# Residual scaled within the output additions; transformed x reloaded in halves; first stage reordered; half butterflies in twos

## The diff under test

- `add_first` multiplies the row tile of x by (1 + rstd) as it adds the first output block, and `add_last` adds minus mean times rstd; GpSimd's eight operations are gone.
- Transformed x comes back in two transfers, the first issued once the last scores are done.
- First stage: x tiles are loaded ahead of constants, the first weighing starts with the half of the features that VectorE itself evacuates, the diagonal tiles get eight places of their own, in `xtra`, and the matmuls of the first transform are spread, two in the middle of a projection and two behind it. Normalizations and transform additions of the later tiles shift by about one projection.
- In the last group, multiplication and transform go by quarters; the butterflies behind it are built quad by quad, two independent pairs at a time, and the first of them stand between those quarters.

```diff
-        diag_s = tmp[:, 2048:2560].bitcast(F32)
...
+        diag_s = xtra.bitcast(F32)
...
+        FORDER = [list(range(8, 16)) + list(range(0, 8)), list(range(16)), list(range(16))]
...
-        HALF = [("early", k, plan_pairs([(JORDER[k], 16 + JORDER[k])])) for k in range(8)]
-        READY = []
-        for k, j in enumerate(JORDER):
-            part = plan_pairs(late[k])
-            part += plan_pairs(([] if k < 8 else [(j, 16 + j)]) + [(32 + j, 48 + j)])
-            part += plan_pairs([(j, 32 + j), (16 + j, 48 + j)])
-            HALF.append(("quad", k, part))
-            READY.append(steps.n)
+        def in_twos(quads):
+
+            todo = []
+            for k in quads:
+                j = JORDER[k]
+                todo += [(p, k) for p in ([(j, 16 + j)] if k < 8 else []) + late[k] + ([] if k < 8 else [(j, 16 + j)])]
+                todo += [(p, k) for p in [(32 + j, 48 + j), (j, 32 + j), (16 + j, 48 + j)]]
+            alone = quads[0] == 0
+            while todo:
+                p, k = todo.pop(0)
+                two, touched = [p], set(p)
+                for i, (other, q) in enumerate(todo):
+                    if alone or q > k + 2:
+                        break
+                    if not touched & set(other):
+                        two.append(todo.pop(i)[0])
+                        break
+                    touched |= set(other)
+                alone = False
+                yield two, plan_pairs(two), [q for q in quads if all(q != x for y, x in todo)]
+
+        READY = [0] * 16
+        HALF = [[], []]
+        for phase in range(2):
+            quads = list(range(8 * phase, 8 * phase + 8))
+            over = set()
+            for tiles, plan, done in in_twos(quads):
+                new = [k for k in done if k not in over]
+                over |= set(new)
+                for k in new:
+                    READY[k] = steps.n
+                HALF[phase].append((tiles, plan, new))
...
+            load_x(2)
+            load_x(3)
+            for dst, src in ((vecs_s, vecs_d), (identf_s, identf_d), (ones_s, ones_d), (h128_s, h128_d)):
+                sy.dma_start(out=dst, in_=src).then_inc(d_const, 16)
             sy.dma_start(out=xtra.bitcast(F32), in_=loraA_d).then_inc(d_loraA, 16)
-            load_x(2)
-            for dst, src in ((vecs_s, vecs_d), (h128_s, h128_d), (identf_s, identf_d), (ones_s, ones_d)):
-                sy.dma_start(out=dst, in_=src).then_inc(d_const, 16)
-            load_x(3)
+            sy.wait_ge(d_w[0], 16)
+            load_x(4)
             load_ropes(0)
-            sy.wait_ge(d_w[0], 16)
-            for n in range(4, 8):
+            for n in range(5, 8):
...
+            sy.wait_ge(t_sc, 128)
+            sy.wait_ge(d_x1s, 64)
+            sy.dma_start(out=yq[:, 0:8192], in_=x1scr_d[:, 0:8192]).then_inc(d_x1l[0], 16)
             sy.wait_ge(t_av, 128)
-            sy.wait_ge(d_x1s, 64)
-            sy.dma_start(out=yq, in_=x1scr_d).then_inc(d_x1l, 16)
+            sy.dma_start(out=yq[:, 8192:16384], in_=x1scr_d[:, 8192:16384]).then_inc(d_x1l[1], 16)
...
+            gp.wait_ge(d_x["a2"], 16)
+            load(LOADS[0])
             gp.wait_ge(d_loraA, 16)
             gp.wait_ge(g_zero, 2)
             gp.tensor_copy(loraA_s.rearrange("p (d c) -> p d c", c=128)[:, :, 0:64],
                            xtra.bitcast(F32).rearrange("p (d c) -> p d c", c=64)).then_inc(g_lora, 1)
-            gp.wait_ge(d_x["a2"], 16)
-            load(LOADS[0])
+            gp.dma_start(out=lb[0:64, :], in_=loraB_d).then_inc(d_lora, 16)
...
-                if k == 28:
-                    for tt in range(8):
-                        gp.wait_ge(d_acc[tt], 16)
-                        gp.wait_ge(v_x2, 12)
-                        gp.tensor_scalar(acc_row(tt), acc_row(tt), stat(onep_s, tt), stat(nmr_s, tt),
-                                         op0=ALU.mult, op1=ALU.add).then_inc(g_acc, 1)
...
+                def transforms(part):
+                    for th, f in FT[part].get(u, []):
+                        first_transform(th, f)
+
+                project(u, lambda: transforms(0))
                 if u in turn_after:
                     turn(turn_after[u])
-                if 4 <= u < 12:
-                    first_transform(0, 2 * (u - 4))
-                    first_transform(0, 2 * (u - 4) + 1)
-                if 19 <= u < 23:
-                    for k in range(4):
-                        first_transform(1, 4 * (u - 19) + k)
+                transforms(1)
...
+                if n == NG - 1:
+                    t.wait_ge(a_sg, 3 * n + 3)
+                    t.wait_ge(v_sg, 4 * n + 4)
+                    t.wait_ge(v_g22, n + 1)
+                    product(t_g, bg["E"], n, "p4", raw_w("g", n, 3), xt4, False)
+                    product(t_g, bg["A"], n, "p3", s_g[:, 3072:4096], b22, False)
+                    return
...
+            last_transform(0)
+            g_close(NG - 1)
+            for j in range(1, 4):
+                last_transform(j)
...
-                    v.wait_ge(t_bc, n - 1)
-                v.tensor_scalar(diag_s[:, (n % 2) * 128:(n % 2) * 128 + 128], identf_s, rstd2(n), None,
+                if n == 0:
+                    v.wait_ge(g_lora, 1)
+                if n == 8:
+                    v.wait_ge(t_bc, 4)
...
+                if u == 5:
+                    for n in range(4, 8):
+                        diag(n)
                 if u == 6:
                     weigh(1, 0, 8)
...
             def add_first(k):
                 og, tt = divmod(k, 8)
                 v.wait_ge(t_o1, k + 1)
                 if og == 0:
-                    v.wait_ge(g_acc, tt + 1)
-                else:
-                    v.wait_ge(v_o1, k - 7)
-                v.tensor_add(acc_at(tt, og), acc_at(tt, og), pj[k % 2]).then_inc(v_o1, 1)
+                    v.wait_ge(d_acc[tt], 16)
+                v.scalar_tensor_tensor(acc_at(tt, og), acc_at(tt, og), stat(onep_s, tt), pj[k % 2],
+                                       op0=ALU.mult, op1=ALU.add).then_inc(v_o1, 1)
...
-                v.tensor_add(acc_at(tt, og), acc_at(tt, og), pj[k % 2]).then_inc(v_o2, 1)
+                v.scalar_tensor_tensor(acc_at(tt, og), pj[k % 2], stat(nmr_s, tt), acc_at(tt, og),
+                                       op0=ALU.add, op1=ALU.add).then_inc(v_o2, 1)
                 if k == 20:
-                    v.wait_ge(d_x1l, 16)
+                    v.wait_ge(d_x1l[0], 16)
                     block_sum(xt1, b12, b11, True, 0)
                 if k == 23:
+                    v.wait_ge(d_x1l[1], 16)
                     block_sum(xt2, b22, xt1, True, 2)
...
+            def left_part(part):
+                tiles, plan, done = part
+                for t in sum((list(p) for p in tiles), []):
+                    k = JORDER.index(t % 16)
+                    if t < 32 and k not in loaded:
+                        v.wait_ge(d_rl[k], 32)
+                        loaded.add(k)
+                half_pairs(plan, 0)
...
+                if n == NG:
+                    v.wait_ge(t_g, 7 * n - 1)
+                    v.wait_ge(a_sg, 3 * n - 1)
+                    v.tensor_add(bg["E"], bg["E"], s2g).then_inc(v_g21, 1)
+                    left_part(HALF[0][0])
+                    last_mul(1)
...
+                if n == NG:
+                    v.wait_ge(a_zh, 4 * NG - 2)
+                    left_part(HALF[0][1])
+                    last_mul(2)
+                    last_mul(3)
...
-            for kind, k, plan in HALF:
-                if kind == "early" or k >= 8:
-                    v.wait_ge(d_rl[k], 32)
-                if kind == "quad" and k == 0:
-                    v.wait_ge(a_zh, 4 * NG)
-                half_pairs(plan, 0)
-            for kind, k, plan in HALF[0:16]:
+            for part in HALF[0][2:] + HALF[1]:
+                left_part(part)
+            v.wait_ge(a_zh, 4 * NG)
+            for tiles, plan, done in HALF[0]:
                 half_pairs(plan, 1)
-                if kind == "quad":
+                for k in done:
...
+                if n == NG:
+                    last_transformed(0)
+                    s.wait_ge(v_g21, n)
+                    gate(n - 1, 1, 0, bg["E"], a_g21)
+                    last_transformed(1)
+                    s.wait_ge(t_g, 7 * n)
+                    gate(n - 1, 0, 1, bg["A"], a_g12)
+                    last_transformed(2)
+                    last_transformed(3)
```

More of the change, by code:

```diff
@@ L192, in build_nc @@
         d_x = {b: sem("d_x_" + b) for b in ("a0", "a1", "a2", "h0", "h1", "xv")}
-        d_x1s, d_x1l, d_acc, d_bs = sem("d_x1s"), sem("d_x1l"), [sem(f"d_acc{t}") for t in range(8)], sem("d_bs")
+        d_x1s, d_x1l, d_acc, d_bs = sem("d_x1s"), [sem("d_x1l0"), sem("d_x1l1")], [sem(f"d_acc{t}") for t in range(8)], sem("d_bs")
         d_sp = [sem("d_sp0"), sem("d_sp1")]
@@ L471, in v_of @@
             return sum(not is_rope(X) for X in range(U))
+        FT = [{}, {}]
```

(81 more changed lines are left out.)

105 lines of the change are left out of this document (52 added, 53 removed).

## The program it belongs to

```python
xn = layernorm(x)
x = x + attn(xn) + ffn(xn)

def attn(x):                       # 16 heads of 128, causal window of 512
    residual = x
    h = x * rsqrt(mean(x * x) + EPS) * norm_w
    Q, K, V = (h @ W.T + h @ A.T @ B.T / 16 for each of q, k, v)
    Q, K = rope(Q), rope(K)
    out = softmax(Q @ K.T / sqrt(128) + mask) @ V
    return residual + out @ wo.T + out @ oA.T @ oB.T / 16

def ffn(x):                        # hidden 2048, inner 8192
    x = fwht(x * SU_ug) / 64       # Walsh-Hadamard transform over 2048
    up   = x @ W_up.T   * (Wscale_up * 64)
    gate = x @ W_gate.T * (Wscale_gate * 64)
    z = fwht(silu(gate) * up * SU_dp) / 64      # over 8192
    return z @ W_down.T * (Wscale_dp * 64)
```

## Baseline

| what | before |
|---|---|
| median of three runs | 2039.74 us |
| profiled execution, its own time | 2039.13 us |
| span of the slowest core in it | 2037.6 us |
| TensorE busy | 1946.4 us (96%) |
| VectorE busy | 1291.2 us (63%) |
| ScalarE busy | 743.6 us (36%) |
| GpSimd busy | 154.5 us (8%) |
| TensorE busy in 48 to 107 us | 50.43 of 59 us, granted clock 0.91 |
| TensorE busy in 107 to 175 us | 56.08 of 68 us, granted clock 0.95 |
| TensorE busy in 645 to 700 us | 49.61 of 55 us, granted clock 0.94 |
| TensorE busy in 780 to 830 us | 44.17 of 50 us, DMA engines 1.04 busy |
| TensorE busy in 1605 to 1640 us | 16.83 of 35 us, granted clock 0.76 |

### Profiler output for the unedited kernel

One profiled execution on the slowest core, in us unless ns is written; L12 is line 12 of the kernel. 1 busy time (PEld: TensorE's weight loads), 2 busy tenths in 40 slices (PEclk: granted clock), 3 DMA queues, 4 the chain that ended last, 5 costly groups with the idle time before them and its releaser, 6 DMA issues.

```text
span 2037.6 us, 32201 instructions; the slowest of 8 cores (2027.6 to 2037.6 us)
## 1 busy us (share of the span) xinstructions
PE 1946.4 (96%) x10088; PEld 925.5 (45%) x10088; DVE 1291.2 (63%) x2602; ACT 743.6 (36%) x1340; POOL 154.5 (8%) x250
## 2 busy tenths in 40 slices
PE   4888999999998998999999999999999799999999
PEld 2443455555554553444444444444444344444444
DVE  6583774674765655566668766776686598492127
ACT  3663565665664550333333333333333300000000
POOL 2000000000002100000000000000000000110010
PEclk9899999999999999999999999999999999999999
DMA  9342743642536339997779877987775788747946
GB/s 251 80 110 63 154 85 68 120 94 58 117 76 178 87 68 268 186 179 153 145 145 200 177 148 147 212 169 148 147 149 119 184 190 154 222 158 151 243 150 222
DMA packets 76117, 304.43 MB, mean 149 GB/s; under 512 B 7920, under 2 KB 13424, under 8 KB 57520
## 3 DMA queue, kind: packets, MB, share of 16 engines
q0 software_dynamic: 35568, 193.21, 50.3%
q1 hardware_dynamic: 40384, 109.15, 16.0%
HBM read 399.07 MB, written 62.91 MB: 227 GB/s over the span
## 4 chain that ended last, share of the span: by engine, by line
PE 90%; DVE 3%; DMA 3%; issue 2%; ACT 1%; DVEq 0%; SPq 0%; ACTq 0%; POOLq 0%
PE sc L1011 30%; PE pj L877 12%; PE sc L1140 9%; PE tv L1011 8%; PE pj L869 8%; PE pj L1140 4%; PE tv L1140 4%; PE pj L957 4%; PE tv L904 2%; PE tv L914 2%; PE sc L892 1%; PE pj L1085 1%; DMA ao<-xs 1%; DMA war<-wsum 1%; PE pj L980 1%
## 5 line engine op out<-in xcount | busy, mean ns | idle before, releaser
L877 PE MATMUL pj<-hreg,war 128*128 128x512 bf16 x1280 | 291.3, 381 | 6.9 <-ACT tmp L1677 6.9
L877 PEld LDWEIGHTS pj<-hreg,war 128*128 128x128 bf16 x1280 | 122.6, 98 | 151.7 <-issue 10.6
L869 PE MATMUL pj<-war,hreg 128*128 128x512 bf16 x768 | 175.7, 382 | 0.6 <-ACT tmp L1677 0.5
L1011 PE MATMUL sc<-yq,war 128*128 128x512 bf16 x768 | 176.2, 379 | 0.0
L1708 ACT COPY tmp<-tv 128x640 bf16<-128x640 bf16 x128 | 88.7, 693 | 158.4 <-PE tv L904 153.3
L1291 DVE CUSTOM_DVE_ANT_0 sc<-sc,mx 128x640 f32<-128x640 f32 x128 | 106.2, 830 | 56.2 <-PE sc L894 52.8
L1011 PE MATMUL sc<-yq,mx 128*128 128x512 bf16 x512 | 120.9, 379 | 0.0
L1701 ACT ACTIVATE tmp<-sc,smax_s 128x640 bf16<-128x640 f32 x128 | 101.9, 796 | 46.8 <-DVE smax_s L1291 45.3
L1011 PEld LDWEIGHTS sc<-yq,war 128*128 128x128 bf16 x768 | 75.2, 98 | 90.6
L869 PEld LDWEIGHTS pj<-war,hreg 128*128 128x128 bf16 x768 | 73.9, 99 | 88.9 <-issue 4.9
L1792 ACT COPY ao<-sc 128x512 f32<-128x512 f32 x96 | 56.4, 587 | 154.3 <-PE sc L1011 154.3
(11 more groups left out here) (354 smaller groups left out, 3621.9 us busy)
## 6 DMA issues: line engine op xcount, KB each, us to landing
war<-wupT POOLq DMA_DIRECT2D x32, 1024.0 KB, 9.6
war<-wgT POOLq DMA_DIRECT2D x32, 1024.0 KB, 10.4
war<-wsum POOLq DMA_DIRECT2D x32, 1024.0 KB, 6.4
war<-wdB POOLq DMA_DIRECT2D x24, 1024.0 KB, 8.7
xtra<-wdT POOLq DMA_DIRECT2D x34, 512.0 KB, 7.4
wsum<-xtra SPq DMA_DIRECT2D x34, 512.0 KB, 2.9
hreg<-xs SPq DMA_DIRECT2D x9, 1024.0 KB, 8.0
war<-wqT POOLq DMA_DIRECT2D x8, 1024.0 KB, 8.8
```

Source lines behind the costliest of these rows:

```text
L869: t.matmul(bank, h_at(seg, d, (i % 4) * 128, 128), wslot(("v", hg, d // 8))[:, (d % 8) * 512:(d % 8 + 1) * 512], start=(d == 0), stop=False)
L877: t.matmul(bank, wslot(w)[:, d * 256 + (i % 2) * 128: d * 256 + (i % 2) * 128 + 128], h_at(seg, d), start=(d == 0), stop=False)
L1011: mm = t.matmul(bank, left[:, d * 128:(d + 1) * 128], right[:, d * 512:(d + 1) * 512], start=(first and d == 0), stop=(d == 7), skip_group ...
```

## Measured

Run time went down by 0.89%.

The changed kernel took 2021.24 us (median of four runs, 2019.96 us at best) against 2041.91 us for the kernel before on the same chip. The ratio is 0.9911, with a 95% interval of 0.9893 to 0.9929, so it is faster by 0.9%, or about 18 us: clear of the noise, and within 2%, to which the forecast gave a chance of 0.86. Both medians take in a disturbed run of the kind in which one half of the cores shows a lower granted clock; the ratio leaves such runs out.

The account below looks back on a forecast made before the run. TensorE, busy for 96% of the span, was taken to bound the kernel, so only standstills could be won: 7 + 8 + 1 + 9 = 25 us, or 2015 us, with a range of 2000 to 2032 us.

Parts of the forecast that it names:

- From gate to down: Gate to down product: TensorE's 14.75 us butterfly wait loses 7 us of later quads' pairs; twos and quarters add; counted 9 us.
- Reload in halves: Reload of transformed x: VectorE can begin block sums before the second half arrives, but TensorE waits little there; counted 1 us.
- First stage: First transform: spreading matmuls and moving work between projections removes about half of TensorE's 15.9 us waits for ScalarE; counted 7 us.
- Output product: Output product's start: without GpSimd's operations, TensorE's 5.39 us wait and the slower clock behind it (some 3 us) go; 8 us.
- The rival: Strongest way to end slower: later first projection, new waits from shifted normalizations, down weights not yet landed; about 2048 us.

## Looking back

### Why the prediction came out as it did

The forecast was 2015 us, 25 us less, in a range of 2000 to 2032; measured were 2021.24 us, about 18 us less. Direction and range held. The sum was four terms; those of the step from gate to down and of the reload in halves missed.

**What made the kernel faster.** Three standstills of TensorE became shorter, by 6.9, 7.4 and 6.9 us (medians of the cores): the first stage, the start of the output product and the step from gate to down. The down product behind them took 4.0 us more, and two stages between them 1.5 us more. The middle one is the one proved most closely: with GpSimd operations put back in a row without gaps, on a tile that nobody needs, the output product's first part took 9.4 us longer again (122.6 for 113.2 us), and the kernel 2031.21 us.

**Output product, forecast 8 us, measured 7.4.** The reading was right: VectorE was held up while GpSimd scaled row tiles, TensorE stood still behind it, and the fused additions don't need GpSimd. The wait of 5.39 us went, and the granted clock in the 55 us around it rose from 0.94 to 1.00. What the forecast didn't see is when this happens. Eight GpSimd operations of the same size, each followed by a gap of 0.17 us, cost TensorE nothing in that stretch (113.2 us with and without them); a VectorE multiplication lasted 1.56 us, until the running operation ended. Sixteen of half the size without gaps made the same multiplication last 10.24 us and the stretch 122.6 us. The cost lay in the row of operations, not in their number. The Trainium skill says of this in "SBUF — State Buffer", section "Who interferes with whom", that a VectorE operation in a two-port mode and a GpSimd operation exclude each other and that the later one is blocked for the whole instruction of the earlier. With gaps the trace agrees (1.56 us, to the end of the one that ran). Without gaps the block outlasted one instruction, 8.63 us across the rest of five of 2.03 us each, and there the measurement decides.

**First stage, forecast 7 us, measured 6.9, for a partly wrong reason.** The forecast named two sources, spreading the transform's matmuls and moving work between projections. Putting the matmuls back in bursts cost 0.3 us at the first scores, putting the loads back 1.3 us, and putting back the order of normalizations, evacuations and additions 10.2 us. So, given the other changes, the order carries the gain: before it, ScalarE stood in a normalization that waited for its x tile's statistics while finished projections waited for their copies, and TensorE idled 5.07 us for the bank; with the order put back that wait of 5.1 us is back. That the order is worth more than the stage's whole gain means that the other changes, with the old order, make the stage 3.3 us slower than before. The likely reason, which was not tested alone, is that TensorE reaches the x tiles earlier and waits for them: its waits for normalized x are 7.8 us there, 0.5 before. That 7 was forecast and 6.9 measured is in part luck. On core 5 the two waits that the forecast wanted to halve, 15.9 us, fell to 4.4 us, and waits for normalized x took 8.2 us of that back; and the first projection starts 5.2 us earlier, which the forecast did not count at all.

**From gate to down, forecast 9 us, measured 6.9 less 4.0.** This is the step that failed. It said that eight pairs of butterflies for later quads leave the path ahead of the first quad (four tiles, ready for the first down matmul) and that this is worth 7 us, and that pairing in twos gives more. There were seven, not eight, and they don't all leave: 15 pairs, eight of them the first quad's own, stood ahead of it before, and 12 stand there now, since the pairing in twos draws pairs of later quads forward. What was gained is the pace (two pairs in 1.34 us in place of 0.87 us for one) and three pairs, by these figures some 5 us (an estimate). With one pair at a time only 8 stand ahead, and the step is 1.0 us shorter still (11.0 for 12.0 us), so the pairing in twos gives nothing at the first quad; the order quad by quad does more. The transforms by quarters were not run alone, and some 2 us of the 6.9 are left for them and the rest.

The part given back was named in the forecast ("weight loads take some back") but mis-sized. TensorE enters the down product while spilled tiles, scales and base tiles still come in, the DMA engines are full (share 1.00 over 31 us), and the weight tile for the fourth quad lands 16.5 us after its issue, for 8.1 us before the change (core 5); TensorE idles 3.46 us for it and its granted clock is 0.91 in the 31 us behind. Over the whole down product, on the median of the cores, TensorE's waits rose from 6.2 to 8.2 us and its granted clock fell from 0.994 to 0.988 of some 400 us, about 2 us each (an estimate), which is the 4.0. Holding two megabytes of the other loads back made that tile land in 8.1 us and moved the wait to later tiles, 3.68 us in three pieces; the kernel was no faster (2022.25 us). The likely reading, argued and not shown, is that the transfers have to fit into the time between gate and down, and there is now less of it.

**Reload in halves, forecast 1 us, measured none.** The stretch from the second part of the output product to the first up product became 0.6 us longer (45.9 to 46.5). TensorE waits there for additions on VectorE between block sums, 5.1 us in all (5.0 before), and no wait of TensorE there was for the reload. The fused addition takes 0.75 us there for 0.69; whether that makes the 0.6 us was not tested, and the halves were not run alone, so their own share stays open.

**The rival** had three parts: a later first projection, new waits in the first stage, and unlanded weights. The first was wrong, as the first projection starts 5.2 us earlier (34.7 for 39.9 us). The other two were real: TensorE waits 8.7 us for normalized x in the first stage of the changed kernel (0.5 before), and the weights were late. The gains were larger.

### What to carry to other kernels

Operations of GpSimd in a row were worse for a VectorE multiplication from SBUF to SBUF than the same operations with a gap between them; where they can't be given up, try letting each wait for something, and look in the timeline for a VectorE operation that ends where the row ends. In a stage with several in-order engines, ask of each instruction that may wait whether one stands behind it that another engine needs already; moving the normalizations, with the copies and additions around them, by about one projection was worth more (10.2 us) than the reordered loads (1.3 us). When a stage is made to start earlier, look first at what its inputs come in with: here a full DMA stretch gave back 4.0 of 6.9 us, and pairing operations for pace was worth nothing where the partner came from work that wasn't needed yet.

### What the runs showed of the hardware

- A VectorE bf16 multiplication of 128x640 (0.39 us alone) that started during a row of GpSimd operations ended only with the row: 8.63 us behind five of 128x2048, 10.24 us behind ten of 128x1024. A gap of 0.17 us was enough to let it in. In the run with gaps an addition with one operand in PSUM (0.73 us) and the masked reduction from PSUM (0.83 us) were not lengthened inside a GpSimd operation; they take 0.74 and 0.83 us in the changed kernel, which has none.
- A weight tile of 1 MB landed 8.1 us after its issue with the DMA engines 0.86 busy over the 31 us around, and 16.5 us after it with a share of 1.00 (core 5 both times).
- A wait of 3.46 us that the trace put down to VectorE was one for a transfer: the quads of that pass were complete some 9 us before it ended, the weight tile landed 0.2 us before it ended, and the wait left its place when other transfers were held back.
